# Attention scores in a fused transformer block: fp32 products grouped ahead of bf16 passes, in fewer and longer stretches

**Profile.** One profiled execution on the slowest core, in us unless ns is written; L12 is line 12 of the kernel. 1 busy time (PEld: TensorE's weight loads), 2 busy tenths in 40 slices (PEclk: granted clock), 3 DMA queues, 4 the chain that ended last, 5 costly groups with the idle time before them and its releaser, 6 DMA issues.

```text
span 540.8 us, 11679 instructions
## 1 busy us (share of the span) xinstructions
PE 503.1 (93%) x4512; PEld 416.4 (77%) x4512; DVE 392.4 (73%) x792; ACT 247.4 (46%) x354; POOL 241.3 (45%) x165
## 2 busy tenths in 40 slices
PE   7966899999999999999999999999999999998990
PEld 4654777788788978798788978788888978776890
DVE  5588887578876788488876888488875886575636
ACT  2464474327444473537443562537453663422330
POOL 3334374264245443664255453663255441624362
PEclk9867999999999999999999999999999999998996
DMA  7470181003502080103302070204302060301021
GB/s 204 159 183 15 39 199 42 1 1 77 120 1 82 0 190 5 59 19 95 99 0 78 0 194 0 74 3 115 79 0 78 0 156 1 80 1 40 0 79 39
DMA packets 30650, 35.22 MB, mean 65 GB/s; under 512 B 1824, under 2 KB 28704, under 8 KB 30624
## 3 DMA queue, kind: packets, MB, share of 16 engines
q1 hardware_dynamic: 30624, 34.86, 24.7%
HBM read 26.27 MB, written 4.39 MB: 57 GB/s over the span
## 4 chain that ended last, share of the span: by engine, by line
PE 78%; DVE 9%; ACT 4%; POOL 3%; issue 2%; DMA 2%; SPq 1%; ACTq 0%; POOLq 0%; DVEq 0%
PE banks L583 30%; PE banks L606 17%; PE banks L414 7%; PE banks L506 6%; PE banks L533 4%; PE banks L444 3%; PE banks L519 3%; PE banks L524 2%; DMA final<-outb_in 2%; PE banks L554 1%; DVE work_c L1045 1%; DVE act_t L1094 1%; PE banks L508 1%; PE banks L399 1%; DVE qpar L1025 1%
## 5 line engine op out<-in xcount | busy, mean ns | idle before, releaser
L583 PE MATMUL banks<-x2s,gh 128*128 128x512 f32 x768 | 193.0, 400 | 5.9 <-DVE act_t L1094 4.5
L583 PEld LDWEIGHTS banks<-x2s,gh 128*128 128x128 f32 x768 | 139.7, 188 | 41.0 <-DVE act_t L1094 5.9
L1276 POOL TENSOR_TENSOR hs<-act_t,hs 128x512 fp32r<-128x512 f32 x64 | 83.0, 1298 | 127.2 <-ACT hs L774 127.1
L606 PE MATMUL banks<-wout,hs 128*128 128x256 f32 x768 | 105.0, 286 | 0.9 <-POOL hs L1276 0.8
L606 PEld LDWEIGHTS banks<-wout,hs 128*128 128x128 f32 x768 | 97.3, 188 | 7.2 <-issue 3.3
L1045 DVE RECIPROCAL work_c<-banks 128x512 f32<-128x512 f32 x16 | 53.7, 3358 | 48.7 <-PE banks L519 48.7
L774 ACT ACTIVATE hs<-act_t 128x512 fp32r<-128x512 f32 x64 | 40.3, 629 | 77.2 <-DVE act_t L1098 73.4
L767 ACT ACTIVATE act_t<-banks 128x512 f32<-128x512 f32 x64 | 38.2, 597 | 61.7 <-PE banks L583 60.3
L1094 DVE SCALAR_TENSOR_TENSOR act_t<-act_t,banks 128x512 f32<-128x512 f32 x64 | 43.9, 687 | 30.1 <-ACT act_t L767 28.7
L781 ACT ACTIVATE pt<-banks 128x1024 f32<-128x1024 f32 x32 | 32.8, 1024 | 50.9 <-PE banks L508 48.1
L506 PE MATMUL banks<-qpair,kpar 64*128 64x128 f32 x512 | 50.3, 317 | 0.5 <-DVE negmax L1037 0.5
(11 more groups left out here) (123 smaller groups left out, 690.5 us busy)
## 6 DMA issues: line engine op xcount, KB each, us to landing
xtok<-x_in SPq DMA_DIRECT2D x8, 512.0 KB, 5.2
work_c<-xn SPq DMA_DIRECT2D x16, 256.0 KB, 3.6
row_aa<-rows_dram SPq DMA_DIRECT2D x16, 256.0 KB, 6.9
xres<-x_in SPq DMA_DIRECT2D x8, 512.0 KB, 7.1
row_af<-rows_dram SPq DMA_DIRECT2D x16, 256.0 KB, 6.8
shift<-rows_dram SPq DMA_DIRECT2D x16, 256.0 KB, 4.3
y<-final SPq DMA_DIRECT2D x7, 512.0 KB, 3.3
x2n<-wqkT_in SPq DMA_DIRECT2D x1, 512.0 KB, 5.2
```

The source lines that it names most:

```text
L583: last = mm(banks[:, base + part, :], gh[:, a, k, w:w + P], x2s[:, b, k, :], start=(n == 0), stop=(n == 5))
L606: last = mm(banks[:, t // 2, D * (t % 2):D * (t % 2) + D], hs[:, c % 2, b, P * t:P * t + P], wout[:, a, c, :], start=False, stop=(c == CH ...
L1276: tt(hs[:, c % 2, 1, :], act_t[:, c % 2, :], hs[:, c % 2, 0, :].bitcast(F32), ALU.subtract)\
```

**Timings so far.**

- time, median of 3: 539.78 us (538.98 to 541.11)
- profiled execution: its own time, its span: 542.6 us, 540.8 us
- TensorE (PE) matmul busy: 503.1 us (93%), 4512 instructions
- VectorE (DVE) busy: 392.4 us (73%)
- ScalarE (ACT) busy: 247.4 us (46%)
- GpSimd (POOL) busy: 241.3 us (45%)
- chain that ended last: PE 78%, DVE 9%, ACT 4%, POOL 3%, issue 2%, DMA 2%
- L583 gate and hidden products: 193.0 us, x768, 5.9 us idle before them
- L606 output products: 105.0 us, x768
- L506 fp32 score products: 50.3 us, x512, mean 317 ns
- L508 bf16 passes: 29.6 us, x256, mean 223 ns
- L781 exponential: 32.8 us, x32, mean 1024 ns
- L1045 reciprocal: 53.7 us, x16, mean 3358 ns
- L1094, L1098 VectorE's two passes of a chunk: 43.9 and 44.0 us, x64, mean 687 and 688 ns
- round from 242.70 to 303.03 us: 60.33 us, PE busy 59.67, granted clock 1.00

**Reference program.**

```python
def _attention(x, W_q, W_k, W_v, W_o):
    ...
    attn = jax.nn.softmax(scale * jnp.einsum('bnqd,bnkd->bnqk', q, k), axis=-1)
    o = jnp.einsum('bnqk,bnkd->bnqd', attn, v)
    o = o.transpose(0, 2, 1, 3).reshape(b, l, dm)
    return o @ W_o.T

def _swiglu(x, gate_w, hidden_w, out_w, out_b):
    return jax.nn.silu(x @ gate_w.T) * (x @ hidden_w.T) @ out_w.T + out_b
...
x = x + a_alpha * _attention(_ada_rmsnorm(x, t, attn_gamma_w, attn_beta_w), W_q, W_k, W_v, W_o)
return x + f_alpha * _swiglu(_ada_rmsnorm(x, t, ffn_gamma_w, ffn_beta_w), gate_w, hidden_w, out_w, out_b)
```

**Change tried.** The quarters' steps are split in two loops: all four fp32 pairs of a quarter first, then its four bf16 pairs. `start` is set only on the first region of each bank, and `stop` only on the last. In the fed rounds the quarters go to banks 4, 6, 4 and 2 instead of always 4. Quarters 0 and 1 follow each other directly, so do `attend(g, 0)` and quarters 2 and 3, and `ffn_out(f, 3)` and `gate_hidden(f, 5)` come behind these. Quarter 3 waits until VectorE has taken chunk 4 from bank 2, and chunk 5 until all four exponentials are done. ScalarE's order is changed to suit.

```diff
--- before.py
+++ after.py
@@ -221,6 +221,10 @@
 
             return 6 - 2 * (n % 2) if later(g) else 2 + 2 * (n % 2)
 
+        def bank_of_st(g, n):
+
+            return (4, 6, 4, 2)[n] if later(g) else 4 - 2 * (n % 2)
+
         def bank_of_v(g):
 
             return 2 if later(g) else 6
@@ -485,27 +489,33 @@
                         last = nc.tensor.transpose(max_t[rows, :], smax[r, half], identb[r, :])
                 last.then_inc(mt_mm, 1)
 
-            def scores(g, n, alternate=False):
-
-                h, base = n // 2, 2 if alternate and n % 2 else 4
+            def scores(g, n):
+
+                h, base = n // 2, bank_of_st(g, n)
                 if n == 0:
                     if not later(g):
                         pe.wait_ge(selectors_ready, 1)
                     pe.wait_ge(negmax_ready, g + 1)
                     pe.wait_ge(qpair_ready, 4 * g + 4)
                     pe.wait_ge(k_ready, 4 * g + 4)
-                elif not alternate:
-                    pe.wait_ge(p_ready, 4 * g + n)
-                elif n >= 2:
-                    pe.wait_ge(p_ready, 4 * g + n - 1)
+                elif n == 2 or not later(g):
+                    if n >= 2:
+                        pe.wait_ge(p_ready, 4 * g + n - 1)
+                elif n == 3:
+                    pe.wait_ge(h_steps, 2 * CH * (g - 1) + 2 * 4 + 2)
+                rows = (slice(0, 64), slice(64, 128))
+
+                def region(i, half):
+                    return banks[:, base + half, 2 * L * i:2 * L * i + 2 * L]
+
                 for i in range(4):
                     b = 4 * (n % 2) + i
-                    rows = (slice(0, 64), slice(64, 128))
-                    dst = [banks[:, base + half, 2 * L * i:2 * L * i + 2 * L] for half in range(2)]
                     for half, r in enumerate(rows):
-                        mm(dst[half], kpar[r, h, b], qpair[r, h, :, L * b:L * b + L], start=True, stop=False)
+                        mm(region(i, half), kpar[r, h, b], qpair[r, h, :, L * b:L * b + L], start=(i == 0), stop=False)
+                for i in range(4):
+                    b = 4 * (n % 2) + i
                     for half, r in enumerate(rows):
-                        last = mm(dst[half], sel[r, SEQ * h + b], negmax[r, :, :], start=False, stop=True)
+                        last = mm(region(i, half), sel[r, SEQ * h + b], negmax[r, :, :], start=False, stop=(i == 3))
                 last.then_inc(st_mm, 1)
 
             def attend(g, h):
@@ -642,22 +652,23 @@
                 if fed:
                     gate_hidden(f, 3)
                     scores(g, 0)
+                    scores(g, 1)
                     ffn_out(f, 2)
                     gate_hidden(f, 4)
-                    scores(g, 1)
-                    ffn_out(f, 3)
                     attend(g, 0)
                     scores(g, 2)
+                    scores(g, 3)
+                    ffn_out(f, 3)
+                    pe.wait_ge(p_ready, 4 * g + 4)
                     gate_hidden(f, 5)
-                    scores(g, 3)
+                    attend(g, 1)
                     ffn_out(f, 4)
-                    attend(g, 1)
                     gate_hidden(f, 6)
                 else:
                     for n in range(3):
-                        scores(g, n, alternate=True)
+                        scores(g, n)
                     attend(g, 0)
-                    scores(g, 3, alternate=True)
+                    scores(g, 3)
                     attend(g, 1)
                 if more:
                     transpose_x(g + 1)
@@ -773,7 +784,8 @@
                     act.wait_ge(out_mm, CH * f + c - 1)
                 nc.scalar.activation(hs[:, c % 2, 0, :], act_t[:, c % 2, :], ACT.Copy).then_inc(h_hi, 1)
 
-            def exp(g, n, base=4):
+            def exp(g, n):
+                base = bank_of_st(g, n)
                 act.wait_ge(st_mm, 4 * g + n + 1)
                 if n >= 2 or later(g):
                     act.wait_ge(o_mm, 2 * g + n // 2)
@@ -834,9 +846,9 @@
                 cut_hi(4)
                 place_v_swapped(0)
                 exp(0, 0)
-                exp(0, 1, 2)
+                exp(0, 1)
                 exp(0, 2)
-                exp(0, 3, 2)
+                exp(0, 3)
                 cut_hi(5)
                 o_split(0, 0)
                 cut_hi(6)
@@ -856,15 +868,15 @@
                             cut_hi(8)
                         keep_x2(f)
                 exp(g, 0)
+                exp(g, 1)
                 tanh(f, 4)
-                exp(g, 1)
-                hidden_hi(f, 4)
                 if ln:
                     scale_x3(g - 2)
+                hidden_hi(f, 4)
                 exp(g, 2)
-                tanh(f, 5)
                 exp(g, 3)
                 o_split(g, 0)
+                tanh(f, 5)
                 hidden_hi(f, 5)
                 tanh(f, 6)
                 o_split(g, 1)
```

**Effect.** Faster: a run takes 1.7% less time than it did.

The kernel after takes 530.25 us (median of 6 runs, 529.9 to 531.32) against 539.7 us for the kernel before on the same chip: a ratio of 0.9825, with a 95% interval of 0.9806 to 0.9845, or 9.45 us faster.

A forecast was written before the change was run, and what follows sets the result against it. TensorE's own time was taken to bound the kernel; 1.2 us in each of seven fed rounds and 0.5 us in the first were summed to about 8.5 us, giving 531.5 us, range 527 to 537.5.

The forecast's parts named there:

- the order inside a quarter: Scores: four fp32 pairs in a row pay the wait before bf16 once, saving about 0.2 us a quarter, 0.75 us a round.
- fewer islands: TensorE's small products between large ones: two fewer stretches a round, 0.24 us each, saving 0.5 us a round.
- The bound: From one K projection to the next TensorE is busy almost without a gap at full clock; only its time counts.
- the waits of the new order: Chunk 5 waits for four exponentials, the fourth quarter for chunk 4; both hold. Late by 1.5 us a round: about 546 us.
- the two row halves fall out of step: In a quarter's scores, the second half's bf16 pass waits for its late fp32 product; 0.05 to 0.07 us for each of three.
- The first round: The first round of the loop, counted apart from the seven fed rounds, was to gain 0.5 us.

**Why the prediction was right, and which of its steps were wrong.**

**The time.** Forecast were 531.5 us, faster by 8.3; measured were 530.25 us, faster by 9.45 (ratio 0.9825, 0.9806 to 0.9845). The main cause is that TensorE, busy nearly without a gap and at the full clock, does the same 4512 matmuls with less time between them: a round of the loop fell from 60.33 to 59.03 us, and the seven fed rounds (those with feed-forward work) at 1.30 us make 9.1 us. Half of a round's gain comes from the order inside a quarter of the scores, the fp32 products first and then the bf16 passes (with that alone: 536.01 against 540.41 us, a round 0.64 us shorter). Half comes from fewer islands, stretches of small products between large ones (with those alone: 535.47 against 540.41 us, a round 0.67 us shorter).

**The bound was read right.** That only TensorE's own time counts in the loop held: the waits of the new order cost no fed round anything. The last exponential was done 0.40 us before TensorE came to chunk 5, which must wait for it, and chunk 4 was taken from its bank 2.2 us before the fourth quarter. Here the kernel could have become slower, and the first margin was not wide: a fourth exponential half a microsecond later would have begun to cost.

**The reason given for the order inside a quarter was wrong, though its size was near.** The prediction said that the two row halves fall out of step, so that a bf16 pass of one half waits for its late fp32 product. They don't. In the kernel before, in narrow windows of the timeline, each pass of the two halves is a single group:

```profile
270.85 0.33 PE L506 MATMUL banks<-qpair,kpar 64*128 64x128 f32 x2
...
271.01 0.28 PE L506 MATMUL banks<-qpair,kpar 64*128 64x128 f32 x2
```

Both halves' first fp32 pass starts at 270.85 and both halves' second at 271.01, 0.16 us later; in a row of fp32 products, as in the kernel after, passes follow each other at 0.11 us (three from 265.69 to 266.02). What comes late is the weights. The loads (PEld) of the kernel before:

```profile
270.80 0.30 PEld L506 LDWEIGHTS banks<-qpair,kpar 64*128 64x128 f32 x4
271.02 0.10 PEld L508 LDWEIGHTS banks<-negmax,sel 64*128 64x128 bf16 x2
271.13 0.30 PEld L506 LDWEIGHTS banks<-qpair,kpar 64*128 64x128 f32 x4
```

The first fp32 load starts with the bf16 pass ahead of it: at 270.80 with that of 270.79, and at 271.13 with that of 271.13. A pair of these loads alone reads 0.19 us, both pairs 0.30 us, so the second follows 0.11 us behind the first; this distance, and not the length of a record, is taken here as the time that a load needs. An fp32 pass (0.11 us) covers it; a bf16 pass (0.056 us) covers half, and some 0.05 us stay bare. Each fp32 product behind a bf16 pass pays that: three a quarter before, none with the order alone. Twelve such joins a round at 0.053 us are 0.64 us, which is what the part alone saved; the prediction took 0.75.

Two kernels speak against a fixed price of changing the type and against halves out of step. With the bf16 pass cut to 64 columns the step stayed at 0.33 us (a round 60.23 us, 0.10 less, not 0.43), because the shorter pass bares more of the load. With it stretched to 256 columns the fp32 products behind it shrank from 0.27 to 0.23 us, and a round grew by 0.23, not 0.64. That the bare time is the weight load's is read from where the loads stand in the trace; no run changed the load itself.

The Trainium skill, "TensorE: Matmul & The Clock Gate", section "LDWEIGHTS (loading the stationary operand)", gives a load a time by its columns alone, as an estimate 128 / 1.2 = 107 ns; the trace's 0.11 us for fp32 weights of 64 rows agrees. For bf16 weights of 128 columns the trace shows less: in the kernel after, four pairs of bf16 passes, each with a load of its own, take 0.23 us in all, so such a load fits into 0.06 us.

**The islands were undersized.** The prediction took 0.24 us for each (0.10 in, 0.14 out); they cost 0.33. One put back into the kernel after gave 533.28 us and a round of 59.36 instead of 59.03 us. What was left out is the other side of the edge: the first large product behind an island also starts 0.1 us late, which hides in the length of the group that follows. Twelve gate products take 2.98 us right behind an island and 2.89 behind output products, with an island after them both times. Two islands at 0.33 are 0.67 us a round, against 0.48 in the sum. The Trainium skill says under "TensorEngine Tiling (Array Packing)", section "Tiling Modes", that changing the tiling mode drains the engine; the trace agrees, with about 0.1 us at each edge and the loads starting only behind it.

**The first round gave nothing.** The prediction put down 0.5 us for it. There TensorE does the second half of the attention only after VectorE's first division, and VectorE comes to this division late because of a queue of its own, on which the order of the scores has no hold. The division starts 44.62 - 34.25 = 10.37 us behind the first scores before and 41.45 - 31.07 = 10.38 us after:

```profile
44.62 3.36 DVE L1045 RECIPROCAL work_c<-banks 128x512 f32<-128x512 f32 x1
```

```profile
41.45 3.36 DVE L1057 RECIPROCAL work_c<-banks 128x512 f32<-128x512 f32 x1
```

So TensorE just arrives earlier and waits 6.0 us instead of 4.0, and from the first scores to the second `attend` it is 48.85 - 34.25 = 14.60 us before and 45.68 - 31.07 = 14.61 us after. Not all of the two microseconds are the change's: with fewer islands alone, where the steps of the first round are those of the kernel before, the wait was 5.1 us in its profiled execution. The row of the waits of the kernel after:

```profile
PE banks L529 <- DVE work_c L1063: 6.0, 1, 6.0
```

**Behind that wait something was given back, which the prediction did not have.** From the second `attend` of the first round to the first gate product it is 21.78 us before and 23.23 us after. The windows of the first ten microseconds of this stretch, for the kernel before and the kernel after, show the granted clock (third number from the end):

```profile
48.85:53.85 5.00, 4.69 (x76) 2.87 (x76) 3.00 (x1) 2.41 (x3) 3.61 (x2) 0.50 0.01 3
53.85:58.85 5.00, 4.59 (x33) 4.32 (x34) 4.20 (x7) 1.70 (x2) 1.29 (x1) 0.97 0.34 105
```

```profile
45.68:50.68 5.00, 4.69 (x76) 2.86 (x76) 3.00 (x1) 2.42 (x3) 3.60 (x2) 0.50 0.01 3
50.68:55.68 5.00, 4.59 (x18) 4.01 (x19) 3.73 (x6) 1.28 (x2) 1.28 (x1) 0.57 0.31 105
```

A clock of 0.50 is the lower of the two levels, and it lasted longer after the wait of 6.0 us. The kernel with one island put back looks the same (wait 6.2 us, clock 0.61, stretch 23.07 us), while the kernel before and the four others, with waits of 4.0 to 5.3 us, had 0.97 to 1.00 there and 21.75 to 21.80 us. Each of these is one profiled execution, and no kernel changed this wait by itself: that the longer wait costs this 1.3 to 1.5 us is a reading, not shown.

**How near the sum was is in part luck.** By its own terms the prediction's sum is 7 x 1.2 + 0.5 = 8.9 us and not the "about 8.5" that it states. The order inside a quarter was put 0.1 us a round too high, the islands 0.2 us too low, and the first round half a microsecond too high, so the errors partly cancelled. The 9.1 us of the rounds don't explain the 9.45 us to the last tenth either. The two profiled executions lie 540.8 - 529.2 = 11.6 us apart: 9.2 us in the seven rounds, nothing in the first, about 1.6 us given back behind it, up to the scores of the next round, and 4.1 us in the start and the end of the kernel, which the change doesn't touch. Single executions of the kernel before differ by up to 3.5 us (538.7 to 542.19). How much of the give-back is in the median of the kernel after stays open.

**What to carry to other kernels.**

Where short bf16 passes alternate with fp32 products of few columns on a full TensorE, group them by type: what counts is whether each pass lasts as long as the weight load behind it; here each fp32 product behind a too short pass cost 0.05 us. Count the changes between full-array and tiled products, and put tiled ones next to each other: here each separate stretch cost 0.33 us, which no wait in the profile shows. Neither gain reached the stretch in which TensorE waits for another engine, so read the chain of each stretch before multiplying by the number of rounds, and look at the granted clock behind a wait that grows.

**What the runs showed of the hardware.**

- A bf16 pass of 64, 128 or 256 columns behind which fp32 weights of 128 columns are loaded: up to the load's 0.11 us its length cost nothing (0.33 us a step with 64 as with 128, and 0.33 to 0.34 us with 256).
- Before an island the load unit stood idle 0.37 us, put down to "issue" in the timeline of the loads before, and its first load started at 270.47, the same time as the first small product. Inside a mode a load runs ahead by one pass; across a change of mode none was seen to.
- A quarter's two halves, in rows 0 to 63 and 64 to 127, ran together in every quarter read, fp32 and bf16: an fp32 step of four instructions takes two passes' time, about 0.22 us in a row of fp32 products.
